# Four attention layers: first keys chunk by chunk, first values as plain 32-bit products, more warm-up

**Profile.** One profiled execution on the slowest core, in us unless ns is written; L12 is line 12 of the kernel. 1 busy time (PEld: TensorE's weight loads), 2 busy tenths in 40 slices (PEclk: granted clock), 3 DMA queues, 4 the chain that ended last, 5 costly groups with the idle time before them and its releaser, 6 DMA issues.

```text
span 243.5 us, 4368 instructions; the slowest of 8 cores (239.5 to 243.5 us)
## 1 busy us (share of the span) xinstructions
PE 224.6 (92%) x1494; PEld 199.2 (82%) x1494; DVE 178.7 (73%) x496; ACT 153.5 (63%) x396; POOL 73.3 (30%) x50
## 2 busy tenths in 40 slices
PE   5499899979999899999799999999799789999994
PEld 4358799869999899899699998788689688998892
DVE  1556798977698657878978765688978457988972
ACT  2345599555676448969468557379647458855750
POOL 1023425721564030139817350027351500000000
PEclk9999999979999999999999999999958999999999
DMA  5899889943112554003723302000000000000000
GB/s 106 237 307 296 250 236 322 301 154 86 57 32 86 156 211 153 4 0 89 178 80 81 94 1 86 3 0 4 0 0 0 4 0 0 3 0 0 4 0 20
DMA packets 10597, 22.17 MB, mean 91 GB/s; under 512 B 880, under 2 KB 6880, under 8 KB 10192
## 3 DMA queue, kind: packets, MB, share of 16 engines
q1 hardware_dynamic: 10576, 21.90, 30.8%
HBM read 21.78 MB, written 0.11 MB: 90 GB/s over the span
## 4 chain that ended last, share of the span: by engine, by line
PE 67%; DVE 16%; ACT 6%; issue 4%; DMA 3%; SPq 1%; POOL 1%; DVEq 0%; ACTq 0%
PE bank L355 40%; PE bank L480 8%; PE bank L522 4%; PE bank L401 4%; PE bank L365 3%; DVE probs L746 3%; DMA wk_raw<-in_wk 3%; PE bank L463 3%; DVE pT_lo L673 3%; PE bank L465 3%; DVE kT L673 3%; PE bank L497 1%; DVE probs L736 1%; ACT wk_hi L544 1%; ACT pT_hi L544 1%
## 5 line engine op out<-in xcount | busy, mean ns | idle before, releaser
L355 PE MATMUL bank<-wv_hi,ctxT_hi 128*125 128x256 f32 (+1 forms) x144 | 44.8, 311 | 1.2 <-DVE kT L673 1.1
L355 PE MATMUL bank<-wv_lo,ctxT_hi 128*125 128x256 f32 (+1 forms) x144 | 41.8, 291 | 0.0
L355 PE MATMUL bank<-wv_hi,ctxT_lo 128*125 128x256 f32 (+1 forms) x144 | 41.8, 290 | 0.0
L595 ACT ACTIVATE probs<-probs,neg_max 112x375 f32<-112x375 f32 x64 | 38.3, 604 | 4.1 <-DVE neg_max L736 3.9
L673 DVE TENSOR_TENSOR kT<-bank,kT 64x376 fp32r<-64x376 f32 x48 | 26.3, 547 | 19.5 <-ACT kT L544 19.0
L853 POOL TENSOR_TENSOR wv_lo<-wv_raw,wv_hi 128x1024 fp32r<-128x1024 f32 (+2 forms) x12 | 28.8, 2399 | 36.6 <-ACT wv_hi L544 36.6
L853 POOL TENSOR_TENSOR wk_lo<-wk_raw,wk_hi 128x1024 fp32r<-128x1024 f32 (+1 forms) x12 | 28.4, 2367 | 30.1 <-ACT wk_hi L544 30.1
L544 ACT ACTIVATE kT<-bank 64x376 fp32r<-64x376 f32 x48 | 22.9, 477 | 22.6 <-PE bank L355 19.0
L544 ACT ACTIVATE pT_hi<-bank 125x336 fp32r<-125x336 f32 x64 | 25.5, 447 | 13.5 <-PE bank L480 13.4
L355 PE MATMUL bank<-ctxT_hi,wk_hi 128*128 128x376 f32 x92 | 32.7, 355 | 0.0
L673 DVE TENSOR_TENSOR pT_lo<-bank,pT_hi 125x336 fp32r<-125x336 f32 x64 | 29.5, 502 | 3.5 <-ACT pT_hi L544 3.3
(11 more groups left out here) (94 smaller groups left out, 466.8 us busy)
## 6 DMA issues: line engine op xcount, KB each, us to landing
wv_raw<-in_wv SPq DMA_DIRECT2D x11, 512.0 KB, 5.2
wk_raw<-in_wk SPq DMA_DIRECT2D x11, 512.0 KB, 5.8
wo<-in_wo SPq DMA_DIRECT2D x3, 1024.0 KB, 14.4
x_wq<-in_wq SPq DMA_DIRECT2D x2, 1024.0 KB, 10.5
wk_raw<-in_wk SPq DMA_DIRECT2D x3, 256.0 KB, 8.0
x_wq<-in_wq SPq DMA_DIRECT2D x1, 768.0 KB, 12.0
ctx_raw<-in_ctxT SPq DMA_DIRECT2D x2, 376.0 KB, 6.8
wv_raw<-in_wv_wide SPq DMA_DIRECT2D x1, 640.0 KB, 5.0
```

What stands on the lines that cost most here:

```text
L355: last = nc.tensor.matmul(dst, lhs(a, c), rhs(b, c), start=(i == 0), stop=(i == total - 1))
L595: nc.scalar.activation(probs[:, n % HELD, e, :], probs[:, n % HELD, e, :], ACT.Exp, bias=neg_max[:, n % HELD, e:e + 1], scale=-1.0, accum_ ...
```

**Old kernel.**

| what | value |
|---|---|
| time, median of 3 | 244.69 us (244.55 to 245.34) |
| span of the profiled execution, slowest core | 243.5 us |
| TensorE busy | 224.6 us (92%) |
| VectorE busy | 178.7 us (73%) |
| ScalarE busy | 153.5 us (63%) |
| GpSimd busy | 73.3 us (30%) |
| moved by DMA | 22.17 MB |
| chain of waits: TensorE / VectorE / ScalarE | 67% / 16% / 6% |

**Task.**

```python
def layer(hidden_states, ctx, mask_A, mask_B, Wq, Wk, Wv, Wo, bo, tokens_A, tokens_B):
    q = hidden_states @ Wq                 # (112, 256) @ (256, 1024)
    k = ctx @ Wk                           # (375, 512) @ (512, 1024)
    v = ctx @ Wv
    # 16 heads of 64
    logits = einsum('bhqd,bhkd->bhqk', q, k) * scale
    col_bias[:, tokens_A] = -20 * (1 - mask_A)
    col_bias[:, tokens_B] = -20 * (1 - mask_B)
    probs = softmax(logits + col_bias)
    return einsum('bhqk,bhkd->bhqd', probs, v) @ Wo + bo + hidden_states
x = layer0(x); x = layer1(x); x = layer2(x); x = layer3(x)
```

**Modification.** Context and first key weights lie in one tensor, chunk by chunk, and come in four DMAs with a semaphore each; TensorE runs both key pieces of unit 0 chunk by chunk, in two banks. The values of unit 0 are plain 32-bit products of the unsplit data, so these weights are no longer split, and the context's low parts are first needed by unit 1; VectorE makes them after the keys of unit 0. Masks and tokens are issued by ScalarE's queue, and all seven steps of layer 0's bias come ahead of the first queries on VectorE. The key weights of unit 1 are issued ahead of the rest of the query weights. There are nine warm-ups instead of five. Layer 0's order becomes queries 0, keys 0 (2), values 0 (1), scores 0, values 0 (2), queries 1, keys 1 (1), scores 1, ...; queries 2 and 3 come after pairs 1 and 2. Two buffers for layer results are used twice.

```diff
-WARM_UP, WARM_UP_AGAIN = 5, 1
+WARM_UP, WARM_UP_AGAIN = 9, 1
 FILL = (
-    {"queries": "4100", "scores": "30000000", "transpose": "12122210", ...
+    {"queries": "3111", "scores": "20000000", "transpose": "12122210", ...
-QUERY_SLOTS = ((-1, -1, 1), (-1, 0, 0), (-1,), (-1, 0, 0))
+QUERY_SLOTS = ((0, 1, 2), (-1, 0, 0), (-1,), (-1, 0, 0))
...
-        ctx_raw = sb("ctx_raw", [P, CTC, TP])
+        first = sb("first", [P, CTC, TP + QW])
+        ctx_raw, wk_first = first[:, :, 0:TP], first[:, :, TP:]
-        wv_raw = sb("wv_raw", [P, 2, CTC, VW])
+        wv_raw = [sb(f"wv_raw{i}", [P, CTC, w]) for i, w in enumerate((QW, VW))]
-        x_after = [sb(f"x_after{i}", [S, C]) for i in range(4)]
+        x_after = [sb(f"x_after{i}", [S, C]) for i in range(2)] * 2
...
@@ sync queue
-            sp.dma_start(masks[:], io["masks"]).then_inc(sems["dma_masks"], 16)
-            sp.dma_start(tok_i[:], io["tokens"]).then_inc(sems["dma_masks"], 16)
-            for i in range(2):
-                part = slice(i * CTC // 2, (i + 1) * CTC // 2)
-                sp.dma_start(ctx_raw[:, part], io["ctxT"][:, part]).then_inc(sems[f"dma_ctx{i}"], 16)
-                sp.dma_start(wk_raw[:, 0, part], io["wk"][0][:, part]).then_inc(sems[f"dma_ctx{i}"], 16)
-            sp.dma_start(wv_raw[:, 0, :, 0:QW], io["wv"][0]).then_inc(sems["dma_wv0"], 16)
+            for c in range(CTC):
+                sp.dma_start(first[:, c], io["ctxT_wk"][c]).then_inc(sems[f"dma_ctx{c}"], 16)
+            sp.dma_start(wv_raw[0][:], io["wv"][0]).then_inc(sems["dma_wv0"], 16)
+            sp.dma_start(wk_raw[:, 1], io["wk"][1]).then_inc(sems["dma_wk1"], 16)
             sp.dma_start(wq[:, 0, :, first_quarter:], io["wq"][0][:, :, first_quarter:]).then_inc(sems["dma_wq0"], 16)
-            unit_weights(1)
+            sp.dma_start(wv_raw[1][:, :, 0:QW], io["wv"][1]).then_inc(sems["dma_wv1"], 16)
...
@@ TensorE
+            def first_keys():
+                for c in range(CTC):
+                    pe.wait_ge(sems[f"dma_ctx{c}"], 16)
+                    for p in range(2):
+                        last = nc.tensor.matmul(piece_bank(NUMBER[("keys", 0, p)])[:, 0:TP], wk_first[:, c, p * P:(p + 1) * P],
+                                                ctx_raw[:, c, :], start=(c == 0), stop=(c == CTC - 1))
+                        if c == CTC - 1:
+                            last.then_inc(sems["pe_p"], 1)
...
             def values(dst, u, t):
+                if u == 0:
+                    if t == 0:
+                        pe.wait_ge(sems["dma_wv0"], 16)
+                    for c in range(CTC):
+                        last = nc.tensor.matmul(dst[0:TK, 0:QW], ctx_raw[:, c, t * TK:(t + 1) * TK], wv_raw[0][:, c, :],
+                                                start=(c == 0), stop=(c == CTC - 1))
+                    return last
...
@@ ScalarE
+            nc.scalar.dma_start(masks[:], io["masks"]).then_inc(sems["dma_masks"], 16)
+            nc.scalar.dma_start(tok_i[:], io["tokens"]).then_inc(sems["dma_masks"], 16)
...
                     if step == ("queries", 0, 0):
                         split_context()
-                        split_values_weights(0)
                     elif step == ("values", 0, 0):
                         split_keys_weights(1)
-                    elif step == ("values", 0, 2):
+                    elif step == ("queries", 0, 1):
                         split_values_weights(1)
@@ VectorE
-            for k in range(EARLY_STEPS):
+            for k in range(BIAS_STEPS):
                 token_bias(0, k)
...
-                    if step == ("queries", 0, 0):
+                    if step == ("keys", 0, 1):
                         split_context()
-                        split_first_weights()
-                    if 2 <= NUMBER[step] < 2 + BIAS_STEPS - EARLY_STEPS:
-                        token_bias(0, NUMBER[step] - 2 + EARLY_STEPS)
@@ GpSimd
-            values_weights(0)
             keys_weights(1)
             values_weights(1)
```

More of the change, by code:

```diff
@@ L36 @@
 BIAS_STEPS = 7
-EARLY_STEPS = 3
 KV_HEADS, HD2 = 4, 16
@@ L191, in split @@
             return [sb(name + "_hi", shape, F32R), sb(name + "_lo", shape, F32R)]
-        ctx_raw = sb("ctx_raw", [P, CTC, TP])
+        first = sb("first", [P, CTC, TP + QW])
+        ctx_raw, wk_first = first[:, :, 0:TP], first[:, :, TP:]
         ctxT = split("ctxT", [P, CTC, TP])
         wk_raw = sb("wk_raw", [P, 2, CTC, QW])
-        wv_raw = sb("wv_raw", [P, 2, CTC, VW])
+        wv_raw = [sb(f"wv_raw{i}", [P, CTC, w]) for i, w in enumerate((QW, VW))]
         wk = split("wk", [P, 2, CTC, QW])
-        wv = split("wv", [P, 2, CTC, VW])
+        wv = [[sb(f"wv_{part}{i}", [P, CTC, w], F32R) for i, w in enumerate((QW, VW))] for part in ("hi", "lo")]
         x_wq = sb("x_wq", [P, 2, CC, S + INNER])
@@ L248, in program @@
         ps_s, ps_t, ps_p, ps_pv, ps_o = bank[0:2], bank[2:4], bank[4:6], bank[6], bank[7]
-        names = """dma_masks dma_rows dma_ctx0 dma_ctx1 dma_x_wq dma_wk0 dma_wk1 dma_wv0 dma_wv1 dma_wq0 dma_wq1 dma_wo0 dma_wo1
+        names = """dma_masks dma_rows dma_ctx0 dma_ctx1 dma_ctx2 dma_ctx3 dma_x_wq dma_wk0 dma_wk1 dma_wv0 dma_wv1 dma_wq0 dma_wq1 dma_wo0 dma_wo1
             dma_wk2 dma_wq2 dma_wo2 dma_out
@@ L253, in program @@
             act_ctx act_wk act_wv act_wk2 act_p act_head act_q act_exp act_t act_o act_root
-            dve_ctx dve_p dve_wv dve_max dve_inv dve_norm dve_t dve_o dve_acc dve_step dve_table dve_ms dve_xn
+            dve_ctx dve_p dve_max dve_inv dve_norm dve_t dve_o dve_acc dve_step dve_table dve_ms dve_xn
             pool_const pool_wk pool_wv pool_wk2 pool_norm pool_base"""
@@ L293, in unit_weights @@
             def unit_weights(u):
-                if u == 2:
-                    sp.wait_ge(sems["pe_p"], NUMBER[("keys", 0, 1)] + 1)
-                elif u > 2:
+                if u > 2:
                     sp.wait_ge(sems["pool_wk"], u - 2)
                 sp.dma_start(wk_raw[:, u % 2], io["wk"][u]).then_inc(sems[f"dma_wk{u % 2}"], 16)
-                if u >= 2:
-                    sp.wait_ge(sems["pool_wv"], u - 1)
                 if u == 2:
-                    sp.wait_ge(sems["dve_wv"], 1)
+                    sp.wait_ge(sems["pe_p"], NUMBER[("values", 0, TCH - 1)] + 1)
+                elif u > 2:
+                    sp.wait_ge(sems["pool_wv"], u - 2)
                 if u == V2_UNIT:
-                    sp.dma_start(wv_raw[:, u % 2], io["wv_wide"]).then_inc(sems[f"dma_wv{u % 2}"], 16)
+                    sp.dma_start(wv_raw[u % 2][:], io["wv_wide"]).then_inc(sems[f"dma_wv{u % 2}"], 16)
                 else:
-                    sp.dma_start(wv_raw[:, u % 2, :, 0:QW], io["wv"][u]).then_inc(sems[f"dma_wv{u % 2}"], 16)
+                    sp.dma_start(wv_raw[u % 2][:, :, 0:QW], io["wv"][u]).then_inc(sems[f"dma_wv{u % 2}"], 16)
             def layer_weights(i):
@@ L356, in three @@
                 return last
-            def keys(dst, u, p):
[L359 to L367, removed]
+            def first_keys():
[6 more added lines that the diff above has]
+                            last.then_inc(sems["pe_p"], 1)
+            def keys(dst, u, p):
                 if p == 0:
                     pe.wait_ge(sems["pool_wk"], u)
+                    if u == 1:
+                        pe.wait_ge(sems["dve_ctx"], CTC)
                 return three(dst[:, 0:TP], lambda a, c: wk[a][:, u % 2, c, p * P:(p + 1) * P],
@@ L374, in values @@
             def values(dst, u, t):
+                if u == 0:
[5 more added lines that the diff above has]
+                    return last
                 if t == 0:
[L376 to L379, removed]
+                    pe.wait_ge(sems["pool_wv"], u)
                 width = values_width(u)
                 return three(dst[0:TK, 0:width], lambda a, c: ctxT[a][:, c, t * TK:(t + 1) * TK],
-                             lambda a, c: wv[a][:, u % 2, c, 0:width], CTC)
+                             lambda a, c: wv[a][u % 2][:, c, 0:width], CTC)
             def warm_up(count):
@@ L535, in _ @@
                     output(step[1])
-                else:
+                elif step == ("keys", 0, 0):
+                    first_keys()
+                elif step != ("keys", 0, 1):
                     piece(NUMBER[step])
@@ L554, in split_values_weights @@
                 act.wait_ge(sems[f"dma_wv{u % 2}"], 16 * (u // 2 + 1))
-                if u >= 2:
+                if u > 2:
                     act.wait_ge(sems["pe_p"], NUMBER[("values", u - 2, TCH - 1)] + 1)
                 width = values_width(u)
-                copy(wv[HI][:, u % 2, :, 0:width], wv_raw[:, u % 2, :, 0:width]).then_inc(sems["act_wv"], 1)
+                copy(wv[HI][u % 2][:, :, 0:width], wv_raw[u % 2][:, :, 0:width]).then_inc(sems["act_wv"], 1)
             def piece(m):
@@ L615, in split_context @@
                 for c in range(CTC):
-                    if c % (CTC // 2) == 0:
```

(16 more changed lines are left out.)

**Predicted.** Up to the end of the first keys the kernel was taken to wait for DMA, then for a slow TensorE. The terms -5.4 + 0.9 + 0.5 = -4.0 us gave 240.7 us, range 239.0 to 243.2.

**Outcome.** The kernel now needs 1.1% more time.

The changed kernel takes 247.58 us (median, 246.71 to 247.70) against 244.62 us in the same comparison: ratio 1.0113, 95% interval 1.0091 to 1.0135. It is slower by 1.1%, where 240.7 us were forecast.

A forecast was written before the change was run, and what follows sets the result against it.

The forecast's parts named there:

- Keys early: First keys, unit 0: context quarters used as they land, so the keys end between 13.2 and 16 us, likely near 14, not 19.43.
- The nine warm-ups: Before the first queries: nine at 0.5 us each fill the gap until 5.32 us, so TensorE should reach the fast pace early.
- the 5.4 us won by the early keys: First keys: 5.4 us gained on the path, since the chain runs through these products into the values.
- 0.9 us for slower plain values: Values of unit 0: twelve plain 32-bit products, about 0.43 us each against 0.35 for the three passes, cost 0.9 us more.
- 0.5 us given back where VectorE is busy: From 42 to 51 us VectorE is busy for 8.71 of 9 us and may give back about half a microsecond.
- a bias step of 1.91 us: Layer 0's bias: one step costs 1.91 us on the chain; the steps move to where VectorE idles.
- Scores 0 one step earlier: Scores 0, one piece earlier: named only within the slower case, as leaving too little work to cover the first softmax.
- the clock's gain at the front: From 1.5 to 8 us TensorE works nearly without pause, reaches 2.4 GHz early; two products of a quarter take 1.25 us.
- a saving of 1.1 us: Ahead of the context: two small issues leave the sync queue (1.08 us), so all of it lands near 11.9 us, not 13.0.
- a rival at about 246 us: TensorE slow through keys and values, scores 0 leave too little work to cover the first softmax: about 246 us; slower 0.08.

**Why the prediction was wrong.**

The prediction was 240.7 us, 4.0 us less than before; 247.58 us were measured. In what follows scores 0 to scores 4 are the products of queries and keys of the first five attention pairs of layer 0. By scores 4 both kernels have done the same work, by scores 3 too.

**The main cause.** The early part of the change works, and three other parts of it give back more than it wins. With the context's low parts, the place of masks and tokens, and layer 0's order put back, the rest of the change is faster than the kernel before: 242.81 against 245.23 us, ratio 0.9894. With all of it the ratio is 1.0113. Putting one part back alone takes away 1.0 points (low parts made early again, in the wait for the data), 0.9 (masks and tokens on the sync queue) and 0.7 (old order); no single one explains the 2.2 points between 1.0113 and 0.9894. Which of the pieces that stay (chunks, plain values, warm-ups, early bias) wins how much was not separated.

**Keys early: right.** The forecast was keys that end near 14 us instead of 19.4. In the changed kernel the values, which follow the keys, start at 12.30 to 15.54 us on the eight cores, in the kernel before at 17.00 to 18.98. The nine warm-ups do their part: the eight records of the first queries took 2.05 us before, and take 1.11 to 1.56 us on the four cores whose data come in time; later, at a granted clock of 1.00 (2.4 GHz), such a group takes 1.04 us.

**The step that failed: that the 5.4 us won by the early keys stay, but for 0.9 us for slower plain values and 0.5 us given back where VectorE is busy.** The lead was treated as carried through layer 0. Of 5.2 us won at the first values, 0.6 us were left at scores 4, on two cores whose clock did not fall between scores 0 and there: TensorE waits 6.3 us in between instead of 2.8, and the plain values cost 1.2 us. One term stood nowhere in the sum. The diff showed the low parts of the context moving from TensorE's wait for the data to behind the keys, and the prediction did not price it. There they run beside GpSimd's first split: four operations in 4.08 us on seven of eight cores. With the low parts put back early they took 1.93 us, and on the one core of the changed kernel where the split came after most of them 1.93 us too. The Trainium skill, "SBUF — State Buffer", section "Who interferes with whom", states that a VectorE operation with two inputs in SBUF, or one in a two-port mode such as a fp32 multiplication by a scalar can use, waits for the whole of a GpSimd operation that reads SBUF and started first. The traces agree: on core 3 the fourth low part starts 0.41 us after GpSimd's split (18.95 against 18.54), lasts 2.69 us instead of 0.55 and ends 0.41 us behind it; a multiplication lasts 2.57 us instead of 0.42 beside another split that starts with it; and with the low parts put back early the maximum, which reads PSUM and SBUF, takes its usual 0.55 us beside a split.

The profile of the kernel before already showed this price. Its chain of waits has a bias step of 1.91 us, which the prediction read as the cost of that step. On the timeline it lasts from 23.13 to 25.11 us beside a split of GpSimd from 22.30 to 24.89; the same line takes 0.42 us at its shortest.

**Scores 0 one step earlier: no gain by itself.** On core 0 scores 0 came at 14.82 us, 10.8 earlier than on core 3 of the kernel before, with fewer pieces done by then. But scores 3, with the same work done, came at 44.74, 1.5 later. On each core TensorE now waits 1.4 us at the value piece behind queries 2 and 2.8 us at queries 3, each time for a bank that VectorE has not emptied. The 2.8 us stand behind a multiplication held up by GpSimd's split; the kernel before has one of 2.60 us too, and behind it TensorE waits only 1.8 us.

**Clock.** The prediction expected the clock's gain at the front, which came, and no loss later. Behind the wait of 2.8 us six of eight cores lose another 1.4 to 2.9 us at the level of 1.2 GHz. In the kernel before a wait of 1.8 us cost four of eight cores 1.6 us.

**The slowest core.** The prediction read one core. In the changed kernel four of eight start their first queries at 7.2 to 7.7 us, when the data land, instead of 5.3 to 5.6. Core 3, one of them, then ran its first keys at half pace (granted clock 0.50 from 9 to 12 us) and was 2.8 us behind core 0 at scores 0, 5.7 at scores 4 and 7.0 at the end. In the last step the clock has a part again: from 165 to 190 us the granted clock is 0.93 on core 0 and 0.86 on core 3; it is 0.86 on all eight cores of the kernel before. The small DMAs that were taken off the sync queue as a saving of 1.1 us are what made room for this: back in their place, the first queries start at 5.06 to 5.53 us on all cores.

**The price of plain values** was 1.2 us instead of 0.9, a small miss. The prediction named a rival at about 246 us: TensorE slow through keys and values, and too little work behind scores 0. The first half held on two cores only (granted clock 0.55 and 0.50 from 9 to 12 us, both with late data). The second did not hold: with the low parts put back early TensorE has no wait for some 13 us behind scores 0, so there was work enough to cover the first softmax. That the rival's number came close to 247.58 is luck.

**What to carry to other kernels.**

Work that moves out of another engine's wait must be priced where it lands: which engine runs beside it there, what it reads, and what queues behind it. Time won at the front counts only at the first point where both kernels have done the same work; compare there, and on all cores, because the slowest one sets the time. A longer wait of TensorE can cost its own length twice, when the clock drops behind it: on one core here 2.80 us of waiting, and 2.9 us more at the level of 1.2 GHz.

**What the runs showed of the hardware.**

- One core of each pair (0 and 1, 2 and 3, 4 and 5, 6 and 7) was late with its first 368 KB in the four kernels with masks and tokens on ScalarE's queue, and none in the kernels with them on the sync queue; which one changes from run to run. In the changed kernel, from 3 to 4 us, core 3 got 81 GB/s and its neighbour, core 2, 264; the late cores of the other pairs got 76 to 95. The Trainium skill, "HBM Reference", section "Specifications (TRN2)", states that two cores share a domain's 716 GB/s; the 345 GB/s of both are far below that, so plain sharing of bandwidth is not what this shows, and the mechanism stays open.
- The granted clock does not show the cold start. In the kernel before, core 6 has it at 1.00 from 11 to 17 us, while its weight loads come every 0.63 us; core 7, with 0.50 from 11 to 16 us, has the same pace. The pace of like instructions is the surer sign.
- A wait of 2.80 us left the clock alone on two cores of eight and took 2.9 us from another; after a wait of 1.8 us it was two to four cores of eight. So the time of the slowest core can move by more than the waits do.
